# First attention: context loads queued ahead of the values' stores, late products in three places of a pair

## The diff under test

The context loads are queued one chunk further ahead: chunk 3 before the loop, and chunk c + 4 after the stores of chunk c's keys and ahead of the stores of the values of chunk c - 1. Before, chunk c + 3 was queued at the head of the loop's turn, behind the values' stores of the turn before. The waits for a free context buffer are the same.

The late products of a pair stand in three places (ahead of each of the two score tiles, and between the scores and the weighing), one or two in each; before, they stood in two places (before and after the weighing), two or three in each. The total and the pair in which they end are unchanged. The second group's loop is written out by itself with the same order.

```diff
-        LATE_SPREAD = 2 * (PAIRS0 - 2)
+        LATE_PLACES = 3
+
+        def late_upto(p, place):
+
+            return min(-(-len(LATE) * (LATE_PLACES * p + place + 1) // (LATE_PLACES * (PAIRS0 - 2))), len(LATE))
...
             load_chunk(2)
+            load_chunk(3)
             for c in range(NCH):
-                if c + 3 < NCH:
-                    load_chunk(c + 3)
                 for i in range(L0.nI):
                     store_keys(L0, c * L0.nI + i)
+                if c + 4 < NCH:
+                    load_chunk(c + 4)
                 if c:
                     store_values(c - 1)
...
-                for g in range(2):
-                    for p in range(PAIRS0 + 1):
-                        if p < PAIRS0:
-                            if p == 0:
-                                if g:
-
-                                    pe.wait_ge(shift_made, 2)
-                                    mm(ps[L0.shift_rows, T0_BANK, 0:P], shift_pair, ident[:, :], True,
-                                       True).then_inc(shift_turned, 1)
-                                else:
-                                    run_on(0, 5)
-                                pe.wait_ge(rows_made, g + 1)
-                            score0(g, 2 * p)
-                            score0(g, 2 * p + 1)
-                        for place in range(2):
-                            if g == 0:
-                                upto = min(-(-len(LATE) * (2 * p + place + 1) // LATE_SPREAD), len(LATE))
-                                while done < upto:
-                                    score_late(done)
-                                    done += 1
-                            if p and place == 0:
-                                weigh0(g, 2 * p - 2)
-                                weigh0(g, 2 * p - 1)
+                for p in range(PAIRS0 + 1):
+                    for place in range(LATE_PLACES):
+                        while done < late_upto(p, place):
+                            score_late(done)
+                            done += 1
+                        if place < 2 and p < PAIRS0:
+                            if p == place == 0:
+                                run_on(0, 5)
+                                pe.wait_ge(rows_made, 1)
+                            score0(0, 2 * p + place)
+                    if p:
+                        weigh0(0, 2 * p - 2)
+                        weigh0(0, 2 * p - 1)
+                pe.wait_ge(shift_made, 2)
+                mm(ps[L0.shift_rows, T0_BANK, 0:P], shift_pair, ident[:, :], True, True).then_inc(shift_turned, 1)
+                pe.wait_ge(rows_made, 2)
+                for p in range(PAIRS0 + 1):
+                    if p < PAIRS0:
+                        score0(1, 2 * p)
+                        score0(1, 2 * p + 1)
+                    if p:
+                        weigh0(1, 2 * p - 2)
+                        weigh0(1, 2 * p - 1)
```

## The computation

```python
# x: 1 x 128 x 256, ctx_768: 1 x 12544 x 192, 16 heads of 16
q = (layernorm(x) @ Wq + bq).reshape(B, N, 16, 16)
k = (y @ Wk + bk).reshape(B, M, 16, 16)
v = (y @ Wv + bv).reshape(B, M, 16, 16)
scores = einsum('bnhd,bmhd->bhnm', q, k) * 0.25
attn = softmax(scores, axis=-1)
out = einsum('bhnm,bmhd->bnhd', attn, v).reshape(B, N, 256)
x = x + relu(out @ W1 + b1) @ W2 + b2
```

## Where the time went without the edit

| | |
|---|---|
| time, median of 3 runs | 1490.79 us (1490.59 to 1495.66) |
| the profiled execution | 1492.23 us, span 1490.5 us |
| busy PE / DVE / ACT / POOL | 92% / 75% / 72% / 13% |
| chain that ended last | PE 80%, DVE 6%, issue 5%, DMA 4%, ACT 2% |
| `DMA W<-in_ctx_dram` on the chain | 4% |

### Profiler output for the unedited kernel

One profiled execution on the slowest core, in us unless ns is written; L12 is line 12 of the kernel. 1 busy time (PEld: TensorE's weight loads), 2 busy tenths in 40 slices (PEclk: granted clock), 3 DMA queues, 4 the chain that ended last, 5 costly groups with the idle time before them and its releaser, 6 DMA issues.

```text
span 1490.5 us, 37910 instructions
## 1 busy us (share of the span) xinstructions
PE 1372.7 (92%) x15595; PEld 904.5 (61%) x15595; DVE 1112.2 (75%) x1678; ACT 1071.8 (72%) x1590; POOL 194.6 (13%) x196
## 2 busy tenths in 40 slices
PE   5776668999999999999999989999999999999989
PEld 2433335666677678433333346777777677777768
DVE  5654557899800177899999998888888888888864
ACT  4555456566699656788888887888888788888841
POOL 6322221000000000500000000000000003342540
PEclk9988889999999999999999999999999999999999
DMA  4444444955566564555655556777777778888920
GB/s 141 157 129 151 149 149 154 240 142 134 135 161 173 172 208 159 197 187 197 234 200 188 189 169 128 145 147 144 144 148 149 149 147 182 178 178 173 214 92 5
DMA packets 137138, 240.01 MB, mean 161 GB/s; under 512 B 10412, under 2 KB 120710, under 8 KB 136966
## 3 DMA queue, kind: packets, MB, share of 16 engines
q1 hardware_dynamic: 136966, 237.58, 60.7%
HBM read 159.30 MB, written 78.23 MB: 159 GB/s over the span
## 4 chain that ended last, share of the span: by engine, by line
PE 80%; DVE 6%; issue 5%; DMA 4%; ACT 2%; POOL 1%; SPq 1%; POOLq 0%; ACTq 0%; DVEq 0%
PE ps L842 80%; DMA W<-in_ctx_dram 4%; DVE W L1582 1%; DVE p L1582 1%; DVE q_all L1582 1%; ACT ctxT_a_hi L1418 1%; ACT W L1386 0%; DVE W L1612 0%; ACT ps L1362 0%; SPq L561 0%; DVE q_all L1910 0%; ACT p L1362 0%; POOL q_all L762 0%; DVE v L1582 0%; DVE att L1582 0%
## 5 line engine op out<-in xcount | busy, mean ns | idle before, releaser
L1582 DVE TENSOR_TENSOR p<-ps,p 128x512 f16<-128x512 f32 (+1 forms) x467 | 350.9, 752 | 62.7 <-ACT ps L1362 60.3
L1362 ACT ACTIVATE p<-ps 128x512 f16<-128x512 f32 (+1 forms) x490 | 329.2, 682 | 93.8 <-PE ps L842 92.6
L842 PEld LDWEIGHTS ps<-q_all,W 128*128 128x128 f16 (+1 forms) x3544 | 229.9, 98 | 71.5 <-issue 7.6
L842 PE MATMUL ps<-q_all,W 128*128 128x128 f16 (+2 forms) x3544 | 261.6, 226 | 10.3 <-DVE p L1582 5.3
L1362 ACT ACTIVATE ps<-ps 128x512 f32<-128x512 f32 x392 | 235.8, 601 | 0.0
L842 PE MATMUL ps<-v,p 128*128 128x130 f16 x3136 | 169.0, 206 | 7.6 <-issue 2.8
L842 PE MATMUL ps<-wv,ctxT_a_hi 128*128 128x512 f16 (+1 forms) x588 | 160.6, 356 | 13.0 <-DVE W L1612 10.0
L842 PEld LDWEIGHTS ps<-v,p 128*128 128x128 f16 x3136 | 146.9, 97 | 14.7 <-issue 5.2
L842 PE MATMUL ps<-W,q_all 64*128 64x448 f16 (+2 forms) x620 | 122.3, 373 | 36.2 <-ACT ctxT_a_hi L1418 31.4
L1582 DVE TENSOR_TENSOR v<-ps,v 128x512 f16<-128x512 f32 x196 | 135.5, 691 | 18.5 <-ACT v L1459 6.2
L842 PE MATMUL ps<-wv,ctxT_b 128*128 128x512 f16 (+1 forms) x504 | 141.7, 351 | 0.0
(11 more groups left out here) (279 smaller groups left out, 1989.5 us busy)
## 6 DMA issues: line engine op xcount, KB each, us to landing
W<-keys_hi SPq DMA_DIRECT2D x54, 896.0 KB, 8.1
W<-keys_low SPq DMA_DIRECT2D x27, 896.0 KB, 11.8
keys_hi<-p SPq DMA_DIRECT2D x75, 224.0 KB, 1.9
keys_low<-p SPq DMA_DIRECT2D x75, 224.0 KB, 1.9
keys_hi<-W SPq DMA_DIRECT2D x65, 224.0 KB, 2.1
keys_low<-W SPq DMA_DIRECT2D x65, 224.0 KB, 1.9
W<-values SPq DMA_DIRECT2D x28, 484.0 KB, 4.3
W<-in_L_ffn_W_dram SPq DMA_DIRECT2D x10, 1024.0 KB, 10.6
```

The lines of the kernel that those rows point to most:

```text
L842: return pe.matmul(out_, lhsT, rhs, start=start, stop=stop, **kw)
L1362: return act.activation(out_, in_, ACT.Exp, scale=scale)
L1582: return dve.tensor_tensor(out_, a, b, op)
```

## Forecast, written ahead of the run

The prediction took late context loads, which stop PE and lower its clock, to bound the first pass: 48 us less, about 4 us given back, 44 us gained, late products 0 to 1 us. It expected 1447 us, between 1440 and 1459.

## On the chip

The kernel now needs 2.9% less time.

| | before | after |
|---|---|---|
| time, median of 4 runs | 1490.69 us (1489.83 to 1495.66) | 1447.97 us (1446.07 to 1450.68) |
| span of the profiled execution | 1490.5 us | 1444.3 us |
| mean granted clock | 0.982 | 0.994 |
| PE busy | 1372.7 us (92%) | 1360.1 us (94%) |

The ratio is 0.9708, with a 95% interval of 0.9682 to 0.9734: 2.9% faster.

What follows compares the result with a forecast made beforehand.

Steps and rivals of the forecast that it cites:

- What bound the first pass: First attention's first pass: nine context loads of 5.1 to 7.5 us on the chain, queued behind the values' store, stop PE.
- The clock: First pass: PE stops and the clock falls to 0.83 to 0.91; unstopped, nine chunks take 13.6 us each at clock 1.00.
- The 4 us given back: First pass: about 4 us deducted from the gain for the cast and for loads and stores that now overlap.
- 44 were counted: First pass: net gain of 44 us, after about 4 us were given back.
- the 48 us before the deduction: First pass: nine chunks fall from 170.5 to 122.4 us, 48 us less, before about 4 us are given back.
- The late products, counted as 0 to 1 us of gain: First attention's late products: neutral, since PE is busy 135.96 of 136.0 us and a third place changes no work; 0 to 1 us.
- The rival: First pass: values' stores pushed back, copies awaiting the single output tile stop PE; chunks 18 to 19 us, 1490 us; same 0.03.
- The two wrong terms: First pass: about 4 us given back for cast and overlap; late products: 0 to 1 us of gain.

## Afterwards

### Why the prediction was right, and where its terms were off

The main cause: the nine context loads that bound the first pass were issued 2.7 to 3.4 us before ScalarE's cast wanted them, and took 5.2 to 7.5 us to land (median 6.4 us). ScalarE works in order, so the cast held back the copy that TensorE waited for, TensorE stood still, and after eight of the nine stalls it worked at half its clock for a while. Issued 12 us or more ahead, the loads are off the chain, and the first pass ends at 219.60 us in place of 266.92 us. With the queue order changed alone the kernel took 1446.14 us against 1489.07 us, ratio 0.9712 (0.9674 to 0.9751); with the late products' places changed alone 1492.48 us, ratio 1.0024 (1.0001 to 1.0048).

- **What bound the first pass.** The prediction read it from the chain: a load of 5 to 7.5 us in each of nine chunks, behind the store of the values, ahead of the copy. That was right, and two kernels confirm it from both ends: with the load between the two parts of the store the time was 1445.38 us, and with the queue untouched but the cast moved behind the third copy of the values 1442.13 us. In both ScalarE waits for no load. With the load issued 4 us later still, the kernel took 1512.94 us against 1490.46 us.
- **The queue's part.** In the stall shown below, the load of 126.35 us follows at once on the values' stores and one load of values (119.21 to 126.25 us in the queue), though by the program its buffer had been free since about two chunks before. The Trainium skill, "DMA: Bandwidth & Descriptors", section "Anatomy of one DMA — SWDGE (gpsimd) path", says that "DMA engines do not wait on semaphores" and that a wait is made by the issuing sequencer. The trace agrees: a wait for values that were still being copied held back a load that had nothing to do with them.
- **The clock.** The prediction counted nine chunks at the 13.6 us that a chunk without a load took at clock 1.00, so it took back both the wait and the slow work after it. That was right: a chunk takes 13.59 us after. How much is which it didn't say. In the chunk shown below TensorE stood from 131.2 to 135.1 us, and the granted clock was 0.50, the lower of its two levels (1.2 GHz of 2.4), from 134 to beyond 140 us. Over the first pass the same 1,420 matmuls kept TensorE busy for 189.45 us before and 172.86 us after. So 16.6 us of the 47.3 us were the clock, and 30.4 us were ScalarE's waits for loads, all of them gone after the change: 47.0 us together. A kernel with the same late loads, but 12 matmuls of no use put into each stall, bears this out: the clock stayed at 1.00 and the first pass was 13.6 us shorter, though ScalarE's waits fell by only 3.0 us. That leaves at least 10.6 us to the clock, and some 17 us when the 7.1 us by which the added products outlasted six of the stalls are counted in. The Trainium skill, "TensorE: Matmul & The Clock Gate", section "HAM oscillation — how this bites in real kernels", describes such a kernel, where a wait for DMA in each tile makes the next one start at the half rate, so that the cost of the change of rate is paid once per tile; this trace agrees, in eight of the nine chunks: behind the shortest wait, 1.8 us, the clock stayed at 1.00.
- **The 4 us given back** for the cast and for loads and stores that overlap: this term was wrong. Chunks with a load and a 1.3 us cast take the same 13.59 us as those without, since ScalarE is busy 9.3 of them and TensorE sets the pace. The loads didn't get slower either: with the values' store behind them and not just ahead, their median landing fell from 6.4 to 4.5 us. The first pass gained 47.3 us where 44 were counted; the 48 us before the deduction were the better number.
- **The late products, counted as 0 to 1 us of gain:** the bound was right, TensorE's own work, but the sign was wrong. The first group of heads takes 144.47 us, 1.8 us more. About 0.6 us of this is a wait at its start: two late products now run ahead of the first scores, and the fourth, among the scores, waits 1.0 us until VectorE has placed the shifts, cleared a region (0.9 us) and reduced the first. The other 1.2 us are busy time of TensorE: the same 2,191 matmuls take 143.14 us in place of 141.91 us when late products and score tiles alternate more often. The same 143.14 us came with the loads in their old order. Why they take longer in this order wasn't tested.
- **The rival,** that the values' stores, pushed back, would stop TensorE through their single output tile: it didn't happen. The first part of the store still lands in about 3.2 us (3.1 before), and the copies into the tile wait for none.

The sum: -47.3 us, +1.8 us, and -0.7 us in all that follows make the 46.2 us between the two profiled spans; the medians lie 42.7 us apart. The two wrong terms partly cancel: 3.3 us too little for the loads, and 1.8 us lost where up to 1 us was counted as gained. That the forecast of 1447 us came within 1 us of the median is luck beyond that, since the profiled execution after was the fastest of its four, and the two measures of the gain differ by 3.5 us.

The same stall of the kernel before in the queue, on ScalarE and on TensorE:

```profile
119.21 6.39 SPq L561 DMA_DIRECT2D values<-q_all  x2
125.70 0.55 SPq L569 DMA_DIRECT2D W<-values  x1
126.35 0.48 SPq L526 DMA_DIRECT2D W<-in_ctx_dram  x1
126.88 0.47 SPq L533 DMA_DIRECT2D keys_hi<-W  x1
127.41 0.42 SPq L535 DMA_DIRECT2D keys_low<-W  x1
```
```profile
132.86 1.31 ACT L1372 CAST stage<-W 128x1344 f16<-128x1344 f32 x1 [3.78 <-DMA W<-in_ctx_dram]
134.08 0.90 ACT L1418 COPY ctxT_a_hi<-ps 128x896 f16<-128x896 f16 x1
```
```profile
135.08 0.93 PE L842 MATMUL ps<-W,q_all 64*128 64x448 f16 x4 [3.90 <-ACT ctxT_a_hi L1418]
```

TensorE by the microsecond around one stall of the kernel before (stretch, us, busy PE, PEld, DVE, ACT, POOL, granted clock, DMA share, GB/s):

```profile
131.00:132.00 1.00, 0.18 (x4) 0.01 (x1) 1.00 (x2) 0.00 (x0) 0.00 (x0) 1.00 0.87 285
132.00:133.00 1.00, 0.00 (x0) 0.00 (x0) 0.06 (x1) 0.14 (x1) 0.00 (x0) 1.00 1.01 389
133.00:134.00 1.00, 0.00 (x0) 0.00 (x0) 0.00 (x0) 1.00 (x1) 0.00 (x0) 1.00 1.05 402
134.00:135.00 1.00, 0.00 (x0) 0.00 (x0) 0.00 (x0) 1.00 (x3) 0.69 (x2) 0.51 0.34 127
135.00:136.00 1.00, 0.92 (x5) 0.22 (x6) 0.00 (x0) 0.47 (x1) 1.00 (x3) 0.50 0.00 0
...
139.00:140.00 1.00, 1.00 (x7) 0.71 (x6) 0.81 (x1) 0.85 (x1) 0.00 (x0) 0.50 0.00 0
140.00:141.00 1.00, 1.00 (x7) 0.74 (x6) 0.81 (x2) 0.06 (x1) 0.00 (x0) 0.57 0.92 357
```

In the first three rows the DMA engines are nearly full and TensorE is all but empty; in the next ones TensorE is full again, but at half its clock, while the DMA engines have next to nothing to do until 140 us. "PE busy" alone would hide that loss.

### What to carry to other kernels

For each load, compare its lead (from its issue to the turn at which the consumer's in-order engine wants it) with its landing time: the wait is the difference, here 6.5 - 2.7 = 3.8 us. A load behind a store whose data are not ready yet has lost its lead; issuing it ahead of the store, issuing it between the store's two parts, or moving the consumer each cured it alike (1446.14, 1445.38 and 1442.13 us against 1489.07 us). Where the stalls take TensorE's clock down, price the gain by a chunk that ran without a stall at the full clock, not by the sum of the waits (here 47.3 us were gained and the waits were 30.4 us); and where an engine's work already fills a stage, as in the first group of heads, don't expect a finer interleaving to help: here it cost 1.8 us.

### What the hardware showed that was not expected

- The clock's part in a stage that waits for DMA: 12 matmuls of no use in each of nine stalls made the kernel 11 us faster (1479.34 against 1490.46 us), with the loads as late as before. Of the 47.3 us that the first pass gained, 16.6 us were matmuls that no longer ran at the lower clock.
- The landing time of one and the same 672 KB load differs with what is queued around it. The median was 6.4 us right behind the values' store (and, in some chunks, another load) and right ahead of the keys' stores, which themselves took 5.8 to 6.2 us; 5.1 us between the two parts of the values' store; 4.5 to 4.6 us behind the keys' stores. With the queue in its old order it was 5.7 to 6.4 us in four kernels. That the transfers share the DMA engines is the likely reason; neither this nor whether the neighbour ahead or the one behind costs more was tested by itself. The shorter landing is why the load issued 4 us later cost 22 us and not the 35 to 50 us expected.
- With late products and score tiles alternating more often, the same 2,191 matmuls kept TensorE busy for 143.14 us in place of 141.91 us, alike with the loads in either order. The cause stays open.
